# The second parts of the rotated inner rows made by VectorE, with the first attention chunks moved into the feed-forward stage

### What is the reference?

```python
x = x + xattn0(layernorm(x), ctx_512, W_k, b_k, gamma, beta)
x = x + ffn0(layernorm(x), w_gate, w_up, w_down)       # the stage that is changed
x = x + xattn1(layernorm(x), ctx_512, ctx_512)         # the stage whose start is changed
x = x + ffn1(layernorm(x), gate_w, w0, w1, wo)         # routed experts, 2 of 8

def h_bitlinear(x, w):      # of ffn0: h_bitlinear(silu(gate) * up, w_down)
    xq = act_quant(fwht(x))      # Walsh-Hadamard rotation, then 8-bit by the row's largest absolute value
    wq = weight_quant(w)         # ternary
    return einsum('bsh,oh->bso', xq, wq)

# xattn1: 32 query heads of width 16 over the normed tokens, 8 key/value heads over ctx_512
scores = einsum('bkgsd,bktd->bkgst', qh, kh) / sqrt(16)
out = einsum('bkgst,bktd->bkgsd', softmax(scores), vh)
```

### What was edited?

VectorE makes all eight halves of the second parts of a batch, and the last of the eight first butterfly stages; GpSimd keeps the other seven. ScalarE rounds each tile in two halves. The token scales are computed column by column. The transposition and down product of a batch's third tile move into the next batch's product steps. The five chunks of batch 0 for the attention are normed, transposed, split and written during the last feed-forward batch: its queries are normed by GpSimd at the end of the third batch, the context's load is issued once all up products are out, the transposed chunks go to free PSUM banks, and the rows of the first units are read back once all rotations are done. The deviations for the query norm are computed for each batch in place of all at once. The diff, cut to its core:

```diff
                 if m < 4:
-                    sp.wait_ge(c_ones, 6)
+                    sp.wait_ge(b_z, 4 * BATCH * ST)
+                    sp.wait_ge(c_ones, 2 if m < 2 else 4)
...
             def phase_b(b):
                 if b == 0:
                     normed_batch(1)
-                for r in range(PAIRS):
+                for r in range(PAIRS - 1):
                     half_rotated(b, r)
-                second_part_of(b, 0, 1)
-                for st in range(1, ST):
-                    second_part_of(b, st, 0)
-                    second_part_of(b, st, 1)
+                if b == BATCH - 1:
+                    dims_split(0, CTX_CHUNK)
+                    dims_split(0, 0)
+                if b == BATCH - 1:
+                    for chunk in range(1, CTX_CHUNK):
+                        dims_split(0, chunk)
                 if b + 2 < BATCH:
                     normed_batch(b + 2)
+                if b + 2 == BATCH:
+                    pool.wait_ge(b_q, BATCH * ST)
+                    normed_queries(0)
 
             def phase_c(c):
-                nc.gpsimd.memset(half_neg_all[:], -0.5).then_inc(c_const, 1)
-                pool.wait_ge(b_x, BATCH * ST)
-                pool.wait_ge(c_const, 1)
-                pool.wait_ge(c_var, 1)
-                nc.gpsimd.tensor_tensor(rstd_all[:], ve_all[:], half_neg_all[:], ALU.pow).then_inc(c_rstd, 1)
-                pool.wait_ge(c_rstd, 1)
-                normed_queries(0)
+                pool.wait_ge(b_dn, BATCH * ST)
                 for v in v_u:
                     nc.gpsimd.memset(v[:], 0.0).then_inc(c_const, 1)
                 pool.wait_ge(c_const, 1 + 8)
                 for v in v_u:
                     nc.gpsimd.memset(v[:].rearrange("p (t c) -> p t c", c=32)[:, :, HD:HD + 1], 1.0).then_inc(c_const, 1)
                 pool.wait_ge(c_const, 1 + 8 + 8)
-                dims_split(0, CTX_CHUNK)
-                dims_split(0, 0)
...
             def first_part(b, st):
                 act.wait_ge(b_rot, 2 * (b * ST + st) + 2)
-                if st == 0:
-                    for half in HALVES:
-                        nc.scalar.activation(token_tile(Z_hi, st)[:, half], token_tile(Y, st)[:, half], ACT.Copy).then_inc(b_zhi, 1)
-                    return
-                nc.scalar.activation(token_tile(Z_hi, st), token_tile(Y, st), ACT.Copy).then_inc(b_zhi, 1)
+                for half in HALVES:
+                    nc.scalar.activation(token_tile(Z_hi, st)[:, half], token_tile(Y, st)[:, half], ACT.Copy).then_inc(b_zhi, 1)
 
             def rotated_rows(b, st, g):
-                act.wait_ge(b_z, 4 * (b * ST + st) + g + 1)
+                n = b * ST + st
+                act.wait_ge(b_z, 4 * n + g + 1)
+                if n >= 2 and g == 0:
+                    act.wait_ge(b_tq2, n - 1)
                 nc.scalar.activation(z_s[st % 2][:, g * D:(g + 1) * D], bank[4 + g], ACT.Copy).then_inc(b_zc, 1)
...
                 if more:
                     first_part_of_tokens(b + 1, 2)
                     first_part_of_tokens(b + 1, 3)
+                else:
+                    chunk_out(0, CTX_CHUNK)
+                    chunk_out(0, 0)
                 first_part(b, 0)
...
+            def half_rotated(b, r):
+                dve.wait_ge(b_y, b * FC + 2 * r + 2)
+                y = [Y[:, chunk_of(r, h) * SEQ:(chunk_of(r, h) + 1) * SEQ] for h in range(2)]
+                for h, op in enumerate((ALU.add, ALU.subtract)):
+                    nc.vector.tensor_tensor(Z[:, chunk_of(r, h) * SEQ:(chunk_of(r, h) + 1) * SEQ], y[0], y[1], op).then_inc(b_half, 1)
+
...
-            def second_part_of_inner(b):
-                dve.wait_ge(b_zhi, b * (ST + 1) + 1)
-                half = HALVES[0]
-                nc.vector.tensor_tensor(token_tile(Y_lo, 0)[:, half], token_tile(Y, 0)[:, half], token_tile(Z_hi, 0)[:, half],
-                                        ALU.subtract).then_inc(b_zlo0, 1)
+            def second_part_of(b, st):
+                for h, half in enumerate(HALVES):
+                    dve.wait_ge(b_zhi, 2 * (b * ST + st) + h + 1)
+                    nc.vector.tensor_tensor(token_tile(Y_lo, st)[:, half], token_tile(Y, st)[:, half], token_tile(Z_hi, st)[:, half],
+                                            ALU.subtract).then_inc(b_zlo, 1)
 
...
             def phase_b(b):
                 more = b + 1 < BATCH
                 for r in range(PAIRS):
+                    if b and r == 4:
+                        tokens_updated(b - 1, 3)
                     gates_scaled(b, r)
-                    if b and r == 0:
-                        inner_scales(b - 1, 3)
                     if more and r == PAIRS - 1:
                         second_part_of_tokens(b + 1, 0)
                         second_part_of_tokens(b + 1, 1)
                     gated(b, r)
                     if b and r == 0:
-                        tokens_updated(b - 1, 2)
+                        inner_scales(b - 1, 3)
                     if b and r == 1:
                         quantised_inner(b - 1, 3)
+                        tokens_updated(b - 1, 2)
+                    if b and r == 2:
                         tokens_statistics(b - 1, 2)
-                    if b and r == 2:
-                        tokens_updated(b - 1, 3)
-                    if b and r == 3:
+                    if b and r == 4:
                         tokens_statistics(b - 1, 3)
+                    if b and r == 5:
+                        queries_deviation(b - 1)
+                half_rotated(b, PAIRS - 1)
                 if more:
                     second_part_of_tokens(b + 1, 2)
+                second_stage(b, 0)
+                if more:
                     second_part_of_tokens(b + 1, 3)
-                second_stage(b, 0)
-                second_part_of_inner(b)
+                second_part_of(b, 0)
                 second_stage(b, 1)
+                if more:
+                    token_maxima(b + 1)
+                second_part_of(b, 1)
+                if more:
+                    token_scales(b + 1)
+                else:
+                    for k in k_r[0:2]:
+                        nc.vector.memset(k[:].bitcast(F32), 1.0).then_inc(c_ones, 1)
+                inner_scales(b, 0)
                 second_stage(b, 2)
                 if more:
-                    token_scales(b + 1)
-                inner_scales(b, 0)
-                if more:
                     quantised_tokens(b + 1)
+                second_part_of(b, 2)
                 quantised_inner(b, 0)
                 if more:
                     scale_diagonals(b + 1)
-                second_stage(b, 3)
-                if more:
                     quantised_tokens_t(b + 1)
                 inner_scales(b, 1)
+                second_stage(b, 3)
                 quantised_inner(b, 1)
-                tokens_updated(b, 0)
+                second_part_of(b, 3)
                 if b + 2 < BATCH:
                     dve.wait_ge(b_normed, ST * (b + 2))
                     norm_statistics(b + 2)
+                tokens_updated(b, 0)
                 tokens_statistics(b, 0)
                 inner_scales(b, 2)
                 quantised_inner(b, 2)
...
                 tokens_statistics(b, 1)
                 if not more:
                     inner_scales(b, 3)
+                    for k in k_r[2:4]:
+                        nc.vector.memset(k[:].bitcast(F32), 1.0).then_inc(c_ones, 1)
+                    quantised_inner(b, 3)
                     tokens_updated(b, 2)
-                    quantised_inner(b, 3)
                     tokens_statistics(b, 2)
                     tokens_updated(b, 3)
-                    tokens_statistics(b, 3)
+
+            def queries_deviation(b):
+                c.wait()
+                for t in range(b * ST, b * ST + ST):
+                    c.inc(nc.vector.bn_aggr(mv_all[:, 2 * t:2 * t + 2], st6_all[:, 6 * t:6 * t + 6]))
+                c.wait()
+                nc.vector.tensor_scalar(ve_all[:, b * ST:(b + 1) * ST], mv_all[:, 2 * b * ST + 1:2 * (b + 1) * ST:2], 1.0, EPS_LN,
+                                        ALU.mult, ALU.add).then_inc(c_var, 1)
 
...
             def phase_c():
-                c.wait()
-                for t in range(TILES):
-                    c.inc(nc.vector.bn_aggr(mv_all[:, 2 * t:2 * t + 2], st6_all[:, 6 * t:6 * t + 6]))
-                c.wait()
-                nc.vector.tensor_scalar(ve_all[:], mv_all[:, 1:2 * TILES:2], 1.0, EPS_LN, ALU.mult, ALU.add).then_inc(c_var, 1)
-                for k in k_r:
-                    nc.vector.memset(k[:].bitcast(F32), 1.0).then_inc(c_ones, 1)
+                dve.wait_ge(c_xt, CTX_CHUNK + 1)
                 nc.vector.memset(nm_parts[:].bitcast(F32), 0.0).then_inc(c_ones, 1)
                 nc.vector.memset(gw[:], 0.0).then_inc(c_ones, 1)
+                for u in (-2, -1):
+                    attention(u)
+                tokens_statistics(BATCH - 1, 3)
+                queries_deviation(BATCH - 1)
```

(130 more changed lines are left out.)

47 lines of the change are left out of this document (25 added, 22 removed).

### What did one profiled run look like?

How to read it: one execution, slowest core, us unless ns; L and a number is a source line. 1 busy time by engine, 2 the same in 40 slices (tenths; PEclk the granted TensorE clock), 3 DMA queues, 4 the chain that set the end, 5 groups by cost and what they waited for, 6 DMA issues and landing times. The chain is left out here.

```text
span 1907.7 us, 24203 instructions
## 1 busy us (share of the span) xinstructions
PE 1598.5 (84%) x8015; PEld 1053.0 (55%) x8016; DVE 989.3 (52%) x1585; ACT 705.2 (37%) x1129; POOL 775.5 (41%) x526
## 2 busy tenths in 40 slices
PE   4344388989898359999998984999999999999998
PEld 2222246565655223334343444787887888878886
DVE  2677678686866258888888824222222222222222
ACT  3443245454445117777776641111111111111111
POOL 1322265445434303152533554566356416262055
PEclk9666599989998759999999986999999999999999
DMA  8020596000000133452434215144044123222168
GB/s 300 1 88 1 194 386 247 1 1 1 1 1 1 37 104 94 128 159 72 130 106 140 88 47 183 58 160 165 23 165 150 38 67 120 109 95 105 34 110 199
DMA packets 90383, 195.88 MB, mean 103 GB/s; under 512 B 7105, under 2 KB 8514, under 8 KB 89666
## 3 DMA queue, kind: packets, MB, share of 16 engines
q1 hardware_dynamic: 71906, 157.07, 24.6%
q0 software_dynamic: 7168, 17.04, 3.9%
q10 hardware_dynamic: 11232, 20.77, 3.2%
HBM read 113.02 MB, written 81.32 MB: 102 GB/s over the span
## 5 line engine op out<-in xcount | busy, mean ns | idle before, releaser
L1479 DVE TENSOR_REDUCE neg_max<-psum 128x2 f32<-128x1024 f32 x256 | 301.3, 1220 | 92.7 <-PE psum L1959 89.9
L1096 ACT ACTIVATE probabilities<-psum 128x512 f32<-128x512 f32 x512 | 270.9, 601 | 85.5 <-PE psum L1986 80.7
L2131 PE MATMUL psum<-expert_weight_parts,sorted_tokens_t_first 128*128 x624 | 250.7, 402 | 9.9 <-POOL expert_weight_parts L881 5.2
L1597 DVE TENSOR_TENSOR expert_inner<-psum,expert_inner 128x512 f32<-128x512 f32 x78 | 54.0, 692 | 392.6 <-ACT expert_inner L1189 387.7
L2133 PE MATMUL psum<-expert_weight_parts,sorted_tokens_t_second 128*128 x624 | 246.8, 396 | 0.0
L2132 PE MATMUL psum<-expert_weight_parts,sorted_tokens_t_first 128*128 x624 | 246.7, 395 | 0.0
L1959 PE MATMUL psum<-key_rows,query_rows 48*128 48x512 f32 x512 | 172.9, 501 | 35.1 <-DMA query_rows<-query_rows_of_units 18.7
L1189 ACT ACTIVATE expert_inner<-psum 128x512 f32<-128x512 f32 x78 | 46.7, 599 | 400.6 <-PE psum L2133 400.6
L1986 PE MATMUL psum<-query_rows,key_rows 50*128 50x512 f32 x512 | 180.2, 448 | 8.7 <-ACT probabilities L1096 5.5
L1997 PE MATMUL psum<-probabilities,value_and_one 128*32 128x512 f32 x1024 | 142.5, 631 | 0.0
L2131 PEld LDWEIGHTS psum<-expert_weight_parts,sorted_tokens_t_first 128*128 128x128 f32 x624 | 117.7, 189 | 41.7 <-issue 15.8
(11 more groups left out here) (266 smaller groups left out, 2912.6 us busy)
## 6 DMA issues: line engine op xcount, KB each, us to landing
sorted_x<-zero_rows SPq DMA_DIRECT2D x9, 3960.0 KB, 31.0
w_of_odd_expert<-in_L_ffn_w SPq DMA_DIRECT2D x8, 2048.0 KB, 9.2
wo_of_expert<-in_L_ffn_wo SPq DMA_DIRECT2D x7, 2048.0 KB, 9.1
query_rows<-query_rows_of_units SPq DMA_DIRECT2D x64, 192.0 KB, 3.5
w_of_even_expert<-in_L_ffn_w SPq DMA_DIRECT2D x6, 2048.0 KB, 11.9
sorted_tokens<-sorted_x ACTq DMA_DIRECT2D x39, 264.0 KB, 2.8
sorted_y<-expert_out ACTq DMA_DIRECT2D x39, 256.0 KB, 2.1
query_rows_of_units<-dims_first SPq DMA_DIRECT2D x32, 256.0 KB
```

The lines of the kernel that those rows point to most:

```text
L1096: nc.scalar.activation(prob[t % 2][:, i * SEQ:(i + 1) * SEQ], bank[4 + n % 3], ACT.Exp, scale=HD ** -0.5).then_inc(c_e, 1)
L1479: nc.vector.tensor_reduce(of_pair[:, p, st, :], ring(("max", (m, i))).rearrange("p (h n) -> p h n", h=2), AX.X, ALU.max, negate=True).then ...
L1597: nc.vector.tensor_tensor(h, bank[2 * half + 1], h, ALU.mult).then_inc(e_h, 1)
L2131: nc.tensor.matmul(out_bank, hi[:, cols], w_r[:, bass.ds(w_at, 512)], start=start, stop=False)
```

### How long did it take before?

| | |
|---|---|
| time, median of 3 runs | 1902.34 us (1901.47 to 1905.26) |
| the profiled execution, its own time | 1909.56 us |
| its span in the trace | 1907.7 us |
| busy: PE | 1598.5 us (84%) |
| busy: VectorE (DVE) | 989.3 us (52%) |
| busy: GpSimd (POOL) | 775.5 us (41%) |
| busy: ScalarE (ACT) | 705.2 us (37%) |
| mean granted TensorE clock | 0.917 of full speed |

### What happened to the run time?

The edit saved 1.5% of the run time.

The changed kernel takes 1872.05 us (median of 4 runs, 1866.33 to 1880.12) against 1901.9 us before (1898.01 to 1905.26): ratio 0.9847, 95% interval 0.9805 to 0.9889, that is 29.9 us less. The two profiled executions lie further apart (spans 1907.7 and 1871.7 us, 36.0 us), because the one of before, at 1909.56 us, was 7.7 us above the median of its kernel. So a sum made of trace times has to come out at 36 and not at 30.

The account below looks back on a forecast made before the run. The prediction took TensorE's idle seam before the attention as the larger cost, the rotation stage as the smaller. 36 + 5 - 1.5 + 6 - 3 + 1.5 = 44 us less: 1902.3 - 44 = 1858 us, range 1844 to 1874.

Parts of the forecast that it names:

- the seam: Between feed-forward stage and attention: the whole gap, TensorE busy 2.01 of 36 us, goes; 36 us less.
- the two smaller ones in the feed-forward stage: Shorter TensorE waits in three batches, 6 us less; in the last batch 3 us more, less 1.5 us.
- The attention's first maxima: First two units' maxima, 23 us: no chunks between, no write wait, higher clock, 5 us less; moved statistics cost 1.5 us.
- The first three batches: Rotation stage: butterfly and half parts sooner, third tile's down product shifted; TensorE waits 2 us less a batch, 6 us.
- Neither case of the prediction: Rotation stage: either TensorE waits less, 6 us in three batches, or VectorE is saturated, 48 us more in four stages.
- The prediction's price for VectorE: Rotation stage: seven halves at 1.22 us add 8.5 us a batch; some returns, an overlapped operation having taken 3.42 us.
- The rival, VectorE saturated: Four rotation stages each stretch by 12 us, 48 us in all, about 1906 us; slower by over 0.2%: chance 0.03.
- The last batch: Context's load and first chunks ahead of the rotation, 3 us more; last tile's quantisation moved forward, 1.5 us less.

### Why was the prediction right in its size, and where it missed?

The forecast was 1858 us (1844 to 1874), 44 us less; the kernel took 1872.05 us, 29.9 us less. The number fell 2 us inside the upper end of the range. The large term, the seam, held; of the two smaller ones in the feed-forward stage one came to nearly nothing, and the other was nearly five times its size.

**The seam, 36 us less: right, and the main cause of the outcome.** The prediction said that the 36 us in which TensorE did 2.01 us of work, between the last down product and the first maximum of the attention, would vanish, because the norm of batch 0's queries, the chunks' transposition, split and writing, and the reading of the rows would run under the last feed-forward batch. From the last down product's start to the first maximum it is 3.56 us, and it was 41.93 us before: 38.4 us less. With the feed-forward part of the change alone, and the attention started as before, the kernel took 1902.69 us against 1903.12 us and the gap was there in full; adding the earlier start gave 1870.66 us on the same chip, 32.0 us less. So the earlier start of the attention is the whole of the measured gain, to within some 5 us.

**The attention's first maxima, 5 us less and 1.5 us back for the statistics: size right, one reason wrong.** From first maximum to first score it is 19.0 us in place of 23.2, 4.2 us less where the two terms make 3.5. The prediction had counted on a higher granted clock too. But after the first maximum, at 650.05 us, the clock stood at 1.00 for only 5.5 us and then at 0.50 until 686 us; before it was 0.50 to 0.52 in the first 37 us of the attention. What went is work and idle time of VectorE between the maxima: it is now busy for 18.07 of 19 us, and was for 19.37 of 23.

**The first three batches, 6 us less from shorter waits of TensorE: wrong, 0.8 us less in the traces.** This is the step that failed. The prediction set VectorE's extra 8.5 us a batch against shorter waits of TensorE, and took it that only saturation could spoil this. The first wait did shrink: from the last up product to the first rotation the second batch needs 10.4 us in place of 12.6. It was given back later: TensorE's waits in that batch add up to 9.5 us, after 9.1 before. The largest is at the fourth tile, 4.45 us. In VectorE's list that tile's second part stands behind the quantisation of the second tile, which waits for ScalarE, and VectorE idles for 4.05 us in front of it; as long as GpSimd made the part, that quantisation did not stand in front of it. With these two calls exchanged and nothing else, the wait was 0.38 us and the kernel took 1855.46 us, 15.2 us less than as changed, of which a higher granted clock may be a part: two executions at the same mean clock were 9.0 us apart. The second largest, 3.72 us for the token scale rows, was none before; the change put their copy on ScalarE behind a scaling that waits for VectorE. No run moved it back. Neither case of the prediction had this in it: the engine has time, its list does not let it use it.

The prediction's price for VectorE was off as well, by luck on the safe side. It set 8.5 us more work a batch against one operation of 3.42 us that would take 1.22. In the traces VectorE was busy for only about 1 us more a batch, because the token scales, put at nothing, fell from 6.9 to 1.3 us in each of these batches. How much of that the column-wise form gives alone was not run.

**The rival, VectorE saturated, each rotation stage 12 us longer, and 1906 us: refuted.** VectorE was busy for 229 of 298.5 us in the first three batches, and with the two calls exchanged the same work took less time. The 12 us had no row behind them: 41.16 us of work and 8.5 more fit in 53. With seven of the eight halves back on GpSimd the kernel took 1866.67 us, 4.0 us less than as changed and within the uncertainty of it, and VectorE waited just as long (4.06 us) at the same place. That run took only 2.4 us a batch off VectorE's busy time, so alone it would not settle this. What GpSimd did win by being outside VectorE's list, it lost in part by holding VectorE up: the overlapped quantisation took 2.89 us in place of 1.23.

**The last batch, 3 us more for the context's load and the first chunks, 1.5 us less at the end: the first right, the sum mis-sized.** From the last up product to the first rotation the batch needs 3.4 us more, of which the 6.52 us wait for the context's load, issued only after the last up product, is the visible part. But up to the last down product the batch lost 7.0 us and not 1.5. With the feed-forward part alone it lost 3.1 us there, and the chunks add 3.8 us. The order on VectorE has a share in it: with the two calls exchanged this stretch was 67.2 us long in place of 70.6 and 71.4 in the two traces of the changed kernel.

By the traces these two terms missed by 5.2 + 5.5 = 10.7 us, and the seam with the first maxima brought 42.6 us in place of 39.5, 3.1 more. So the stages of the traces give 36.4 us where 44 were forecast. The medians lie only 29.9 us apart, mainly because the profiled execution of before was 7.7 us above its median; executions of one kernel differ by as much (1866.33 to 1880.12 us for the changed one).

### What carries over to other kernels?

A stage boundary at which the busiest engine waits for norms, transposes, and a trip through DRAM can be worth more than the work moved inside the stages, as it was here (32.0 us against none that could be measured): start the next stage's first work under the last one's tail, as soon as its inputs exist, and check in the trace that the rows land before they are needed. When an operation moves to another engine, look at what will stand in front of it in that engine's list, not only at whether the engine has time: a wait in front of ready work costs the same as work. One exchange of two calls took 15.2 us off here, about 9 us of it at the same granted clock. Price a moved operation by the two engines' rows and by what the old engine did to its neighbours meanwhile, the smallest ones included.

### What did the runs show of the hardware?

An operation on VectorE that overlaps a two-input one on GpSimd can take much longer than alone: 3.42 us in place of 1.22 before the change (two inputs), and 2.89 in place of 1.23 for a quantisation with a single input. In both it ended about 1.1 us after GpSimd's did (490.61 after 489.53 us, 425.31 after 424.22 us), as if it had waited for that one's end. The delay doesn't shrink with the operation: before the change three operations over 128x4 values took 2.20 to 2.31 us each beside GpSimd's, and 0.17 us each at 238.56 us, when GpSimd was idle. Operations over 128x1 values were not delayed, 0.34 us for four during a GpSimd operation from 395.59 us on, nor was a reciprocal over 128x4 (0.17 us). The two savings, 2.2 us at the rotated values and 5.6 us at the token scales, are most of the reason why some 8.5 us of work could be added to a batch while VectorE was busy for only about 1 us more in it (229.26 in place of 226.11 us over three batches). The Trainium skill, "GPSIMD Engine Reference", section "1. Specifications", says that the engine's SBUF interfaces are shared with VectorE, with contention for instructions of VectorE that have two SBUF inputs or run in a two-port mode; the rows agree for the two-input operation; for the single-input ones they show the delay, without showing the mode. Its section "4.1 Engine selection" puts GpSimd at about twice VectorE's time for two-input operations, and the rows here have 2.49 against 1.22 us.

The granted clock at the attention's start was low without a gap before it. In the changed kernel TensorE came from 61 us with 51.82 us of work at a granted clock of 0.94; it was granted 1.00 (2.4 GHz) until 655.6 us and then 0.50 (1.2 GHz) until 686 us, while it worked in short bursts between VectorE's reductions, 11.14 us of work in the first 19 us. Between the first maximum and the fall of the clock it stood idle for at most 0.86 us at a time.
